# Routed experts: three sums in DRAM and a loop unrolled by six

### Which function is being tuned?

```python
topk_w, topk_ids = jax.lax.top_k(scores, TOP_K)              # 6 of 64
topk_w = topk_w / (jnp.sum(topk_w, axis=-1, keepdims=True) + EPS)
comb = comb.at[jnp.arange(T)[:, None], topk_ids].add(topk_w)  # T = 2048
gu = jnp.einsum('th,efh->tef', x, w_gate_up)
g, u = (gu[..., :FFN], gu[..., FFN:])                         # FFN = 176
act = jax.nn.silu(g) * u * comb[:, :, None]
routed = jnp.einsum('tef,ehf->th', act, w_down)
...
x = _layernorm(x + routed + shared)
```

### Which lines change?

There are three sums instead of two, tiles go to them in turn, and two of them are zeroed ahead instead of one. The loop over tiles is unrolled by six instead of four, with six buffers each for fetched rows, row numbers and `y`; a tile's rows are fetched eight tiles ahead instead of six. Three sums are read back and added. The two rings written out ahead of the loop are of six tiles as well. The DRAM room for the tiles is 174 tiles instead of 168, cleared by six DMAs instead of four.

```diff
-RING = 4
+RING = 6
+SUMS = 3
...
-        self.sums = [nc.dram_tensor(f"moe_sums{i}", (T + P, E), F32, kind="Internal").ap() for i in range(2)]
+        self.sums = [nc.dram_tensor(f"moe_sums{i}", (T + P, E), F32, kind="Internal").ap() for i in range(SUMS)]
...
-            sp.dma_start(r.sums[1].rearrange("(n p) e -> p n e", p=P),
-                         r.blank[:, None, 0:E].to_broadcast([P, NT + 1, E])).then_inc(r.blanked, 16)
+            for one in r.sums[1:]:
+                sp.dma_start(one.rearrange("(n p) e -> p n e", p=P),
+                             r.blank[:, None, 0:E].to_broadcast([P, NT + 1, E])).then_inc(r.blanked, 16)
...
-        PER = RING // 2
+        PER = RING // SUMS
         TURNS = TILES // RING
...
             for c in range(NC):
-                for i in range(2):
+                for i in range(SUMS):
                     sp.dma_start(back[i][:, c * U:(c + 1) * U, :],
                                  r.sums[i][c * C:(c + 1) * C, :].rearrange("(n p) e -> p n e", p=P)).then_inc(finished[c], 16)
...
             def body(past, g, i):
                 pool.wait_ge(weighed, LEAD + g * RING + i + 1)
 
-                if past is not None or i >= 2:
-                    pool.wait_ge(summed[i % 2], (g * PER + i // 2) * 16)
+                if past is not None or i >= SUMS:
+                    pool.wait_ge(summed[i % SUMS], (g * PER + i // SUMS) * 16)
                 pool.sem_inc(released)
-                pool.indirect_dma_start(out=r.sums[i % 2][:, :], out_offset=bass.IndirectOffsetOnAxis(ap=sidx[i][:, 0:1], axis=0),
-                                        in_=y[i][:], in_offset=None, compute_op=ALU.add).then_inc(summed[i % 2], 16)
+                pool.indirect_dma_start(out=r.sums[i % SUMS][:, :], out_offset=bass.IndirectOffsetOnAxis(ap=sidx[i][:, 0:1], axis=0),
+                                        in_=y[i][:], in_offset=None, compute_op=ALU.add).then_inc(summed[i % SUMS], 16)
...
                 if past is not None:
-                    dve.wait_ge(summed[i % 2], (past * PER + i // 2 + 1) * 16)
+                    dve.wait_ge(summed[i % SUMS], (past * PER + i // SUMS + 1) * 16)
                 dve.tensor_copy(sidx[i][:], row[i][:])
...
-                dve.wait_ge(finished[c], 32)
+                dve.wait_ge(finished[c], SUMS * 16)
                 dve.tensor_tensor(r.x[:, rows, :], back[0][:, rows, :], back[1][:, rows, :], ALU.add)
+                dve.drain()
+                dve.tensor_tensor(r.x[:, rows, :], r.x[:, rows, :], back[2][:, rows, :], ALU.add)
                 dve.drain()
```

More of the change, by code:

```diff
@@ L1101, in _ @@
             whole = r.tiles.rearrange("(n p) c -> p n c", p=P)
-            for n in range(0, TILES + 2 * RING, (TILES + 2 * RING) // 4):
-                sp.dma_start(whole[:, n:n + (TILES + 2 * RING) // 4, :],
-                             r.blank[:, None, :].to_broadcast([P, (TILES + 2 * RING) // 4, ROW])).then_inc(r.blanked, 16)
+            for n in range(0, TILES + 2 * RING, (TILES + 2 * RING) // 6):
+                sp.dma_start(whole[:, n:n + (TILES + 2 * RING) // 6, :],
+                             r.blank[:, None, :].to_broadcast([P, (TILES + 2 * RING) // 6, ROW])).then_inc(r.blanked, 16)
             sp.dma_start(r.sums[0][T:T + P, :], r.blank[:, 0:E]).then_inc(r.blanked, 16)
-            sp.dma_start(r.sums[1].rearrange("(n p) e -> p n e", p=P),
-                         r.blank[:, None, 0:E].to_broadcast([P, NT + 1, E])).then_inc(r.blanked, 16)
+            for one in r.sums[1:]:
+                sp.dma_start(one.rearrange("(n p) e -> p n e", p=P),
+                             r.blank[:, None, 0:E].to_broadcast([P, NT + 1, E])).then_inc(r.blanked, 16)
         @block.gpsimd
@@ L2734, in experts_stage @@
         y = [sb(f"y{i}", [P, E]) for i in range(RING)]
-        back = [sb(f"back{i}", [P, NT, E]) for i in range(2)]
+        back = [sb(f"back{i}", [P, NT, E]) for i in range(SUMS)]
         stats = sb("stats", [P, NT, 6])
@@ L2765, in experts_stage @@
         weighed = sem("weighed")
-        summed = [sem(f"summed{i}") for i in range(2)]
+        summed = [sem(f"summed{i}") for i in range(SUMS)]
         released = sem("released")
@@ L2833, in _ @@
         def _(pool):
-            pool.wait_ge(r.blanked, 6 * 16)
+            pool.wait_ge(r.blanked, (6 + SUMS) * 16)
             for n in range(NT):
@@ L2905, in gateup @@
                 carried[i] = lane
-                if i >= 2:
-                    pe.reg_mov(lanes[i - 2], lane)
+                if i >= RING - 2:
+                    pe.reg_mov(lanes[i - (RING - 2)], lane)
                 pe.wait_ge(noted, turn)
@@ L2923, in down @@
                 n = i % 2
-                lane = carried[i] if i < 2 else pe.snap(lanes[i - 2], min_val=0, max_val=HELD - 1)
+                lane = carried[i] if i < RING - 2 else pe.snap(lanes[i - (RING - 2)], min_val=0, max_val=HELD - 1)
                 pe.wait_ge(hkept, turn)
@@ L2937, in body @@
                 if past is not None or i >= 2:
-                    down((i + 2) % RING, turn)
+                    down((i + RING - 2) % RING, turn)
                 xturn(g + (i + 2) // RING, (i + 2) % RING)
@@ L2945, in _ @@
             hturn(1, last)
-            down(2, last)
-            pe.wait_ge(weighed, more * RING + (LEAD + 2))
-            down(3, more * RING + (RING + 2))
+            down(RING - 2, last)
+            pe.wait_ge(weighed, more * RING + (LEAD + RING - 2))
+            down(RING - 1, more * RING + (RING + 2))
         @block.scalar
@@ L3053, in body @@
                 elif past is not None:
-                    weigh(j - 2, i + 2, None if isinstance(past, int) else past - 1)
+                    weigh(j - 2, i + RING - 2, None if isinstance(past, int) else past - 1)
                 note(g + (i + 2) // RING, (i + 2) % RING)
@@ L3059, in _ @@
             more = rings(dve, body)
-            weigh(more * RING + RING - 2, 2, more - 1)
-            weigh(more * RING + RING - 1, 3, more - 1)
+            weigh(more * RING + RING - 2, RING - 2, more - 1)
+            weigh(more * RING + RING - 1, RING - 1, more - 1)
             for c in range(NC):
                 rows = slice(c * U, (c + 1) * U)
-                dve.wait_ge(finished[c], 32)
+                dve.wait_ge(finished[c], SUMS * 16)
                 dve.tensor_tensor(r.x[:, rows, :], back[0][:, rows, :], back[1][:, rows, :], ALU.add)
+                dve.drain()
+                dve.tensor_tensor(r.x[:, rows, :], r.x[:, rows, :], back[2][:, rows, :], ALU.add)
                 dve.drain()
```

### What does the profiler show before the change?

The page is one execution under the profiler, slowest core; times in us unless marked ns, Lnnn a source line. Parts: engine busy times, 40 slices in busy tenths (PEclk is TensorE's granted clock), DMA queues, the critical chain, the costliest instruction groups (busy, mean ns, idle before and its releaser), DMA issues. The chain is left out here.

```text
span 3029.9 us, 43289 instructions
## 1 busy us (share of the span) xinstructions
PE 2456.5 (81%) x12765; PEld 1546.8 (51%) x12767; DVE 1903.2 (63%) x4041; ACT 1594.1 (53%) x3562; POOL 933.8 (31%) x799
## 2 busy tenths in 40 slices
PE   4899999987999997577777955877768849699995
PEld 1456666654666665344444532333345514366663
DVE  4778888875888887788885136777444442233333
ACT  2577777755777773588894113655524410122232
POOL 0335544423545543000000021100021117455554
PEclk8899999998999998666656976999969969799997
DMA  2122122002121220740000000000010015588886
GB/s 67 36 69 42 55 58 43 15 15 63 50 63 43 55 37 28 255 146 1 1 1 34 0 19 1 1 1 1 1 25 1 1 59 175 161 196 188 196 201 153
DMA packets 127985, 193.69 MB, mean 64 GB/s; under 512 B 17697, under 2 KB 89121, under 8 KB 126497
## 3 DMA queue, kind: packets, MB, share of 16 engines
q1 hardware_dynamic: 84320, 135.37, 15.8%
q0 software_dynamic: 23616, 33.24, 5.8%
q10 hardware_dynamic: 19872, 22.90, 2.9%
HBM read 123.56 MB, written 67.91 MB: 63 GB/s over the span
## 5 line engine op out<-in xcount | busy, mean ns | idle before, releaser
L573 POOL TENSOR_TENSOR h_mix<-h_decay,cb 128x768 f32<-128x768 f32 x128 | 251.9, 1968 | 378.5 <-ACT h_decay L661 378.5
L238 DVE SCALAR_TENSOR_TENSOR h_pre<-h_px,h_par,h_pre 128x510 f32<-128x510 f32 (+2 forms) x384 | 286.5, 746 | 104.7 <-ACT h_pre L680 84.8
L2849 POOL DMA_INDIRECT moe_sums<-ex_y,ex_sidx x132 | 205.6, 1557 | 191.7 <-issue 74.8
L605 PE MATMUL h_px<-x_cols,h_w 128*128 128x512 f32 x512 | 244.3, 600 | 21.4 <-DMA h_d<-d_skip 21.4
L610 PE MATMUL h_pz<-x_cols,h_w 128*128 128x512 f32 x512 | 243.9, 599 | 8.9 <-DVE h_gate L719 8.8
L640 PE MATMUL h_po<-h_wo,h_h 128*128 128x256 f32 x1024 | 243.7, 382 | 4.1 <-issue 4.1
L692 ACT ACTIVATE h_xt<-h_pxt,h_sel 128x128 f32<-128x128 f32 x512 | 145.9, 367 | 148.4 <-PE h_pxt L629 148.4
L1242 ACT ACTIVATE xq_ex<-xq_ps,xq_nmax,xq_qs 128x512 f32<-128x512 f32 x256 | 205.4, 846 | 2.6 <-DVE xq_nmax L1298 2.5
L2912 PE MATMUL ex_pg<-ex_w,ex_xT 128*128 x528 | 189.6, 482 | 14.6 <-DVE ex_row L3034 10.9
L640 PEld LDWEIGHTS h_po<-h_wo,h_h 128*128 128x128 f32 x1024 | 185.8, 191 | 25.1 <-issue 4.7
L2969 ACT ACTIVATE ex_gate<-ex_pg 128x176 f32<-128x176 f32 x132 | 41.9, 317 | 257.9 <-DVE ex_row L3034 247.2
(11 more groups left out here) (400 smaller groups left out, 5621.1 us busy)
## 6 DMA issues: line engine op xcount, KB each, us to landing
h_cumb<-cum_rows SPq DMA_DIRECT2D x32, 1024.0 KB, 9.5
moe_tiles<-blank SPq DMA_DIRECT2D x4, 6804.0 KB, 45.4
ex_w<-moe_w SPq DMA_DIRECT2D x64, 352.0 KB
ex_xg<-moe_tiles ACTq DMA_DIRECT2D x138, 162.0 KB, 3.3
ex_wd<-moe_wd SPq DMA_DIRECT2D x64, 176.0 KB
h_w<-w_xg SPq DMA_DIRECT2D x8, 1024.0 KB, 11.7
h_wo<-w_out SPq DMA_DIRECT2D x8, 512.0 KB, 11.6
ex_back<-moe_sums SPq DMA_DIRECT2D x8, 512.0 KB, 7.7
```

The lines of the kernel that those rows point to most:

```text
L238: ins = dve.scalar_tensor_tensor(out=out[:, :, back:S], in0=src[:, :, 0:S - back], scalar=par[:, at + CK - 1 - back:at + CK - back], in1=o ...
L573: pool.tensor_tensor(mix[j % 2][:], decay[j][:], cbj, ALU.mult).then_inc(matched, 1)
L605: mm = pe.matmul(px[j % 2][:].rearrange("p u l -> p (u l)"), w_in[s.pg][:, k, j, 0, :], r.xT[:, k, s.p * 2 * S:(s.p + 1) * 2 * S], start=( ...
L2849: pool.indirect_dma_start(out=r.sums[i % 2][:, :], out_offset=bass.IndirectOffsetOnAxis(ap=sidx[i][:, 0:1], axis=0), in_=y[i][:], in_offse ...
```

### How fast was the old version?

| what | value |
|---|---|
| time, median of three runs | 3025.8 us (3025.41 to 3030.62) |
| profiled execution | 3031.66 us, span 3029.9 us |
| adds into the sums (L2849, GpSimd) | 132, busy 205.6 us, mean 1557 ns |
| gate and up matmuls (L2912, TensorE) | 528, busy 189.6 us |
| SiLU of a tile (L2969, ScalarE) | 132, mean 317 ns, idle before them 257.9 us |
| read-back issues (L2825) | 8 of 512 KB |
| DMA, tenths busy in the last seven slices | 5 5 8 8 8 8 6 |

### What was expected?

The prediction took the ScalarE and VectorE round trip, delayed by VectorE's 16.8 us of waits for adds, to set the loop's pace. It summed 3025.8 - 20 (loop) + 7 (tail) = 3013 us, with 8 in 10 between 3000 and 3025.

### Faster or slower?

The kernel now needs 1.0% less time.

| | before | after |
|---|---|---|
| median | 3026.14 us (3025.41 to 3030.62, 4 runs) | 2996.37 us (2993.0 to 2997.54, 4 runs) |
| profiled execution | 3031.66 us, span 3029.9 us | 2995.96 us, span 2994.2 us |
| until the first add into a sum | 2626.2 us | 2622.6 us |
| first to last add, 131 steps | 373.7 us, 2.853 us a tile | 334.7 us, 2.555 us a tile |
| last add to the end | 30.0 us | 36.9 us |

The ratio after to before is 0.9897 (0.9880 to 0.9914): faster by about 30 us, where 13 us were forecast and 3000 us was the lower bound. By the two spans, which differ by 35.7 us (the profiled execution of before was 5.5 us above the median), the loop gave 39.0 us, the tail took 6.9 us more, and the kernel ahead of the loop was 3.6 us shorter.

What follows compares the result with a forecast made beforehand.

Steps and rivals of the forecast that it cites:

- what it called slack: Tile loop: GpSimd's 58.8 us of waits for an earlier add on the same sum, said not to delay the loop, mostly.
- the 16.8 us that VectorE was seen to wait for adds: Tile loop: VectorE's waits before refilling a buffer of y, said to delay the round trip directly; nearly all expected to go.
- the whole loop: Loop over tiles of routed rows: expected to lose about 20 us, to some 2.7 us a tile.
- 2.53 us between two SiLUs: Tile loop: time between successive SiLUs where nothing waited for an add, taken as the ScalarE and VectorE round trip.
- The loop's turns: Tile loop: turns 11 times less often, 22 rounds instead of 33; estimated 0.3 us a turn, 3 us more gained.
- The tail: Read-back after the loop: a third sum adds 2 us for the first chunk and 4.9 us of adds, together 7 us.
- The extra blanking: Zeroing of the third sum: lies where the DMA queues then stand idle, so expected to be hidden.
- The way to the other side: Loop: DMA engines, 80% busy, slow adds and weight loads; only the tail remains, 3033 us; slower given 0.10.

### Why was the prediction right in direction, and wrong in size and in what it called slack?

**The main cause.** The loop was bound by the adds of the two sums, and the third sum lifted that: an add is issued only when the one before on the same sum has landed, and with two sums a pair of adds went out every 5.7 us, 2.85 us a tile. With two sums in the otherwise changed loop (unrolled by six, six buffers, rows fetched eight tiles ahead) the adds spanned 367.3 us; with three they spanned 334.7 us. With four sums in the old loop of four they spanned 340.7 us, against 373.7 us in the kernel before. So more sums are worth 33 us in the loop, by single profiled executions. The median times, with the tails taken off, give 25 us for the four sums, and the ratios to before 37 us for the third sum in the loop of six. The adds themselves became no quicker: from issue to landing one took 4.8 us (median) with two sums and with three. The kernel with the loop of six and two sums took 3020.0 us, against 3020.5 us of the kernel before on the same chip (ratio 0.9998, 0.9985 to 1.001); the whole change had the ratio 0.9897.

**Where the gain was mis-sized.** The forecast took the 16.8 us that VectorE was seen to wait for adds as all that the third sum could give, and called GpSimd's 58.8 us of waits for adds mostly slack. That step failed. The term of 16.8 us turned out to be 33 us, and the whole loop gave 39.0 us and not 20. GpSimd's waits were no slack but the bound of the loop. In the trace before, the add's product was ready 5.4 us (median) before the add started, only two of 132 adds waited for it, and 71 waited for the landing of the add before on the same sum. The chain of work that ended last, in the page before, had the adds at 8% of the whole span, more than any other line, and no line of the other engines' work in the loop above 0%. GpSimd's part of the timeline before shows the bound:

```profile
2752.74 1.55 POOL L2849 DMA_INDIRECT moe_sums<-ex_y,ex_sidx  x1 [2.77 <-issue]
2754.60 1.56 POOL L2849 DMA_INDIRECT moe_sums<-ex_y,ex_sidx  x1 [0.30 <-issue]
2758.86 1.55 POOL L2849 DMA_INDIRECT moe_sums<-ex_y,ex_sidx  x1 [2.70 <-DMA moe_sums<-ex_y,ex_sidx]
2760.72 1.56 POOL L2849 DMA_INDIRECT moe_sums<-ex_y,ex_sidx  x1 [0.30 <-issue]
2764.87 1.55 POOL L2849 DMA_INDIRECT moe_sums<-ex_y,ex_sidx  x1 [2.59 <-issue]
2766.72 1.56 POOL L2849 DMA_INDIRECT moe_sums<-ex_y,ex_sidx  x1 [0.30 <-issue]
```

The adds go out in pairs, one on each sum, and in these rows a pair comes every 6.1 and 6.0 us, 3.0 us a tile; over the whole loop it is 5.7 us. The products of these adds were ready 5.2 to 6.3 us before. The add of 2752.74 us landed after 5.36 us, and the next on its sum was issued 0.76 us later. The same trace has a stretch in which VectorE does not wait for an add, as buffers of `y` are still free, though GpSimd does:

```profile
2653.24 0.32 ACT L2969 ACTIVATE ex_gate<-ex_pg 128x176 f32<-128x176 f32 x1 [1.71 <-DVE ex_row L3034]
...
2663.68 0.32 ACT L2969 ACTIVATE ex_gate<-ex_pg 128x176 f32<-128x176 f32 x1 [1.69 <-DVE ex_row L3034]
```

These are four tiles in 10.44 us, 2.61 us each. The pace of 2.853 us less 2.61 us, times 131, is 32 us, close to what the third sum turned out to be worth. The forecast had 2.53 us between two SiLUs that nothing held up, which leaves out the longer interval once a round, and did not hold the loop's 2.85 us against it. The size could be read before the change; the waits that one engine shows could not give it.

**Why VectorE's own waits fall short.** Its wait is one link of a ring that runs over TensorE and ScalarE too. In the trace before, a stalled tile reads:

```profile
2752.08 0.15 DVE L3045 CAST ex_sidx<-ex_row 128x1 uint32<-128x1 f32 x1 [0.73 <-DMA moe_sums<-ex_y,ex_sidx]
...
2753.23 0.14 DVE L3034 COPY ex_row<-ex_xg 128x1 f32<-128x1 f32 x1
2753.52 1.45 PE L2912 MATMUL ex_pg<-ex_w,ex_xT 128*128 x4 [0.38 <-DVE ex_row L3034]
...
2754.35 0.32 ACT L2969 ACTIVATE ex_gate<-ex_pg 128x176 f32<-128x176 f32 x1 [2.84 <-DVE ex_row L3034]
...
2756.22 0.14 DVE L3034 COPY ex_row<-ex_xg 128x1 f32<-128x1 f32 x1
...
2757.02 0.32 ACT L2969 ACTIVATE ex_gate<-ex_pg 128x176 f32<-128x176 f32 x1 [1.81 <-DVE ex_row L3034]
```

VectorE waited 0.73 us for an add and so noted its tile late; the gate and up matmul then waited for that note, and the SiLU came 1.12 us after the note instead of 0.80 us in the next tile. Over the kernel the matmul's idle time is in the groups of the page, first before, then after:

```profile
L2912 PE MATMUL ex_pg<-ex_w,ex_xT 128*128 x528 | 189.6, 482 | 14.6 <-DVE ex_row L3034 10.9
```

```profile
L2914 PE MATMUL ex_pg<-ex_w,ex_xT 128*128 x528 | 181.5, 466 | 2.5 <-issue 1.6
```

So TensorE's 10.9 us of waits for VectorE went with VectorE's 16.8 us. These are in part the same time and are not to be added. VectorE's own account of the 39.0 us closes: from the first to the last add it idled 17.0 us less before noting the row numbers of an add (`ex_sidx`), where the waits for adds fall, 9.9 us less before the product of SiLU and up, 8.5 us less before noting a tile's weights, and was busy 3.6 us less. The 9.9 us go with the loop of six: that idle time was 140.4 us in both loops of four and 130.5 and 130.7 us in those of six with three and two sums. How the stalls made up the rest was not shown.

**The loop's turns.** The forecast gave 0.3 us a turn, 3 us in all. In the loop of four with four sums the longer interval of a round is 2.79 us beside 2.51 to 2.53, as it is 2.82 us beside 2.53 to 2.55 in the undisturbed stretch above, so a turn may cost about 0.27 us; that the turn makes this interval longer was only argued. The loops of four and of six, neither held up by adds, differ by 6.0 us, which holds the turns and whatever the buffers and the earlier fetch bring. With two sums nothing of it showed in the time, 3020.0 us against 3020.5 us.

**The tail.** Forecast 7 us longer; measured 36.9 - 30.0 = 6.9 us, of which the first chunk took 1.9 us (forecast 2) and the rest 5.0 us (forecast 4.9). With four sums it was 44.2 us, another 7.3 us. This step was right.

**The extra blanking.** Expected to be hidden. With one zeroed sum the first add came at 2626.2 and 2620.2 us, with two at 2622.6 and 2620.2 us, with three at 2618.4 us: more zeroing did not delay the loop.

**The way to the other side.** It was that busier DMA engines slow the adds until nothing is gained. The engines did get busier; the stretch from the first to the last add, before and after (busy times of PE, PEld, DVE, ACT and POOL, then clock, DMA share, GB/s):

```profile
2626.00:2999.90 373.90, 351.73 (x1555) 237.21 (x1552) 135.46 (x649) 111.65 (x388) 204.00 (x131) 0.99 0.84 185
```

```profile
2622.60:2957.30 334.70, 327.48 (x1553) 239.25 (x1551) 131.83 (x649) 112.03 (x388) 203.92 (x131) 1.00 0.93 206
```

The share rose from 0.84 to 0.93, yet an add took the same 4.8 us (median) to land, and nobody waited for one, apart from 0.2 us: with three sums an add has three tiles' time, 7.7 us, in which to land.

### What carries over to other kernels?

Before a wait is called slack, look whether the chain of work that ended last runs through what it waits for: here it did, for 62% of the loop. When several engines form a ring, estimate the gain of lifting one wait as the pace now less the pace of an undisturbed stretch, times the rounds (here 32 us); the wait that one engine shows can be only a part of it (here 16.8 us). For a resource used in turn, divide the time from one use to the next of the same one by the number of them: 5.7 us over two sums is 2.85 us a tile, above the 2.6 us of the undisturbed stretch, and over three it would be 1.9 us, below it. A longer "issue" gap, or one put down to an engine that had long been done, can be a semaphore wait that stands in the code: of GpSimd's 144.7 us of waits for landings the lists of waits named 58.8 us.

### What did the runs show of the hardware beyond what was expected?

An indirect DMA is short on its engine and long on its way. GpSimd shows a mean of 1557 ns for an add before and after, yet after the change, between 2630 and 2905 us, an add took 4.8 us (median) from issue to landing:

```profile
moe_sums<-ex_y,ex_sidx POOLq DMA_INDIRECT x108, 4.8
```

The Trainium skill's page "Perfetto Trace Analysis" (DMA Instruction — SWDGE (GPSIMD)) says that the profile ends such an instruction when its descriptors are written, and not when the data have moved; this trace agrees, 1.56 us against 4.8 us. The Trainium skill's page "DMA: Bandwidth & Descriptors" (Anatomy of one DMA) fits 2.0 us plus the bytes over 436 GB/s; for the 128 KB of an add that is an estimate of 2.3 us, and the 4.8 us measured here, in a loop whose DMA engines are 93% busy, decide.

With the adds out of the way the chain of the changed kernel has several limits close together. In the first 100 us of the loop, 2622.6 to 2722 us, it is nearly all TensorE's matmuls, 2.49 us from one tile to the next:

```profile
by line: PE ex_pg L2914 47.9%; PE ex_po L2929 34.4%; PE ex_ph L2921 8.7%; PE ex_ph L2901 4.4%; PE ex_pg L2901 4.2%; issue 0.6%
...
2641.18 1.19 PE ex_pg L2914 x4
...
2643.67 1.19 PE ex_pg L2914 x4
```

Then, to 2784 us, it runs through the loads of expert weights, and from there on mostly along ScalarE and VectorE:

```profile
2745.17 5.44 DMA ex_wd<-moe_wd
2751.29 5.19 DMA ex_wd<-moe_wd
2757.18 4.14 DMA ex_wd<-moe_wd
2762.01 4.85 DMA ex_wd<-moe_wd
```

One expert follows the other every 4.8 to 6.1 us, about two tiles' time, so these loads are close to the pace of the loop. Lifting them alone would leave TensorE's 2.49 us of the 2.555 us a tile, at my estimate at most 131 x 0.065 = 8.5 us; what would bind next was not tried.
